# Self-attention scores and values as three passes of high and low operands, with the side work moved

### What does this kernel compute?

```
qkv = einsum('bsh,ph->bsp', layernorm(x), weight_qkv)     # 4 groups x (4 q + k + v) x 128
scores = where(causal, einsum('bsgqd,btgd->bgqst', q, k) / sqrt(128), min)
out = einsum('bgqst,btgd->bsgqd', softmax(scores), v)
x = x + einsum('bse,he->bsh', out, weight_proj)
```

### What does the change do?

Scores and values become three float32r products each. Queries, keys, values and turned probabilities are kept as a high part, which ScalarE rounds on its way out of PSUM, and a low part, which VectorE subtracts (`low_chain`, `low_values`, `low_turned`); the low part of a turned unit is made one step after the turn. The turned probabilities are packed, so that the columns that a pv product reads lie side by side. The queries are kept for one batch rather than two. `side_work` has other steps for the chains: q3 of a batch is made in that batch's own step 1, no longer in the batch before it, and the prologue has five projections rather than six; outputs come before pv in a step; the values of the next batch are turned in step 15. The raw weights come in by pieces in buffers that the low parts then take over. The diff, cut to its core:

```diff
 def side_work(b, first, last):
-    plan = {6: ["k"], 7: ["v"], 8: ["q0"], 10: ["q1"], 11: ["vt"], 12: ["q2"], 14: ["q3"]}
+    plan = {1: ["q3"], 7: ["k"], 9: ["v"], 11: ["q0"], 13: ["q1"], 15: ["q2", "vt"]}
     if b == BATCH - 1 and last:
-        plan = {18: ["y0", "y1", "y2", "y3"]}
+        plan = {1: ["q3"], 18: ["y0", "y1", "y2", "y3"]}
     if b > 0 or not first:
-        plan[2], plan[3], plan[4] = ["y0"], ["y1"], ["y2", "y3"]
+        plan[3], plan[4], plan[5] = ["y0"], ["y1", "y2"], ["y3"]
     return plan
...
             score, done = b * UNITS + s + 1, b * UNITS + s - 1
             if s < UNITS and score < BATCH * UNITS + (not last):
                 ops.append(("score", score))
-            if b == 0 and UNITS // 2 <= s < UNITS // 2 + QPG:
-                ops.append(("split_out", s - UNITS // 2))
-            if b == BATCH - 1 and s < NPROJ and not last:
-                ops.append(("split_in", s))
-            ops += [("chain", c, (b + 1) % BATCH) for c in plan.get(s, []) if c[0] != "y"]
+            if b == 0 and 10 <= s < 10 + QPG:
+                ops.append(("split_out", s - 10))
+            if b == BATCH - 1 and 2 <= s < 2 + NPROJ and not last:
+                ops.append(("split_in", s - 2))
+            ops += [("chain", c, b if c == "q3" else (b + 1) % BATCH) for c in plan.get(s, []) if c[0] != "y"]
+            ops += [("out", int(c[1]), b if s > UNITS else b - 1) for c in plan.get(s, []) if c[0] == "y"]
             if s <= UNITS + 1 and done % TOK_TILES == 0 and (done >= TOK_TILES or not first):
                 ops.append(("pv", done // TOK_TILES - 1))
             if s <= UNITS and (done >= 0 or not first):
                 ops.append(("turn", done))
-            ops += [("out", int(c[1]), b if s > UNITS else b - 1) for c in plan.get(s, []) if c[0] == "y"]
...
-PROLOGUE = [(0, ()), (1, ()), (2, range(4, 8)), (3, ()), (4, range(8, 12)), (5, range(12, 16))]
+PROLOGUE = [(0, ()), (1, ()), (2, range(4, 8)), (3, ()), (4, range(8, 16))]
...
         xl = sba("xl", [P, KC, BATCH * SEQ], F32R)
-        w_raw = sba("w_raw", [P, KC, NPROJ * P])
...
+        with ExitStack() as come:
+            w_raw = come.enter_context(nc.sbuf_tensor("w_raw", [P, KC, NPROJ * P], F32))
+            wo_raw = come.enter_context(nc.sbuf_tensor("wo_raw", [P, QPG, HID], F32))
         wl = sba("wl", [P, KC, NPROJ * P], F32R)
-        woh = sba("woh", [P, QPG, HID], F32R)
         wol = sba("wol", [P, QPG, HID], F32R)
-        q_t = sba("q_t", [P, 2, QPG, SEQ])
-        k_t = sba("k_t", [P, 2, SEQ])
+        qh = sba("qh", [P, QPG, SEQ], F32R)
+        ql = sba("ql", [P, QPG, SEQ], F32R)
+        kh = sba("kh", [P, 2, SEQ], F32R)
+        kl = sba("kl", [P, 2, SEQ], F32R)
         v_t = sba("v_t", [P, SEQ])
-        v_s = sba("v_s", [P, 2, TOK_TILES, D])
-        probs = sba("probs", [P, 4, SEQ])
-        pt = sba("pt", [P, TOK_TILES, SEQ])
+        vh = sba("vh", [P, 2, TOK_TILES, D], F32R)
+        vl = sba("vl", [P, 2, TOK_TILES, D], F32R)
+        pth = sba("pth", [P, 4 * TOK_TILES - 3, P], F32R)
+        ptl = sba("ptl", [P, 4 * TOK_TILES - 3, P], F32R)
+        probs_all = sba("probs", [P, TOK_TILES * (TOK_TILES + 1) // 2 * P])
+        probs = [probs_all[:, i * (i + 1) // 2 * P:(i + 1) * (i + 2) // 2 * P] for i in range(TOK_TILES)]
         ah = sba("ah", [P, QPG, SEQ], F32R)
+        with ExitStack() as come:
...
-                pe.matmul(ps[:, S_BANK + u % 2, 0:w], q_t[:, b % 2, h, i * P:w], k_t[:, b % 2, 0:w],
-                          start=False, stop=True, skip_group_check=True).then_inc(s_s, 1)
+                for q, kk in ((qh, kh), (qh, kl), (ql, kh)):
+                    ins = pe.matmul(ps[:, S_BANK + u % 2, 0:w], q[:, h, i * P:w], kk[:, b % 2, 0:w],
+                                    start=False, stop=True, skip_group_check=True)
+                ins.then_inc(s_s, 1)
...
-                if n >= 2:
-                    pe.wait_ge(s_q, n - 1)
+                if n == 3:
+                    pe.wait_ge(s_q, 2)
+                elif n >= 2:
+                    pe.wait_ge(s_ql, n // 2)
...
-                            pe.wait_ge(s_q, N_QKV * g + NPROJ * (u // UNITS) + 3 + unit_of(u)[1])
+                            pe.wait_ge(s_ql, head_ready(g, u // UNITS, unit_of(u)[1]))
...
-                        pe.wait_ge(s_te, turns_done(g, t) - 1)
+                        pe.wait_ge(s_tl, turns_done(g, t) - 1)
...
-                        pe.wait_ge(s_te, turns_done(g, t))
+                        pe.wait_ge(s_tl, turns_done(g, t))
                         for j in reversed(range(TOK_TILES)):
-                            ins = pe.matmul(ps[:, O_BANK + h % 2, j * P:], v_s[:, b % 2, j, :], pt[:, j, j * P:],
-                                            start=(j == TOK_TILES - 1), stop=True, skip_group_check=True)
+                            for v, p in ((vh, pth), (vl, pth), (vh, ptl)):
+                                ins = pe.matmul(ps[:, O_BANK + h % 2, j * P:], v[:, b % 2, j, :],
+                                                p[:, 4 * j:3 * j + TOK_TILES, :].rearrange("p i n -> p (i n)"),
+                                                start=(j == TOK_TILES - 1 and (v, p) == (vh, pth)), stop=True,
+                                                skip_group_check=True)
                         ins.then_inc(s_pv, 1)
...
-                    ins = act.copy(k_t[:, b % 2, :], src)
+                    ins = act.copy(kh[:, b % 2, :], src)
...
-                    ins = act.mul(q_t[:, b % 2, name, :], src, ATT_SCALE)
+                    ins = act.mul(qh[:, name, :], src, ATT_SCALE)
...
+            def low_chain(piece, b, bank, value):
+                dve.wait_ge(s_q, value)
+                src = ps[:, G_BANK + bank, :]
+                if piece == 0:
+                    ins = dve.tensor_tensor(kl[:, b % 2, :], src, kh[:, b % 2, :].bitcast(F32), ALU.subtract)
+                else:
+                    h = PROJ_ORDER[piece]
+                    ins = dve.scalar_tensor_tensor(ql[:, h, :], src, ATT_SCALE, qh[:, h, :].bitcast(F32), ALU.mult,
+                                                   ALU.subtract)
+                ins.then_inc(s_ql, 1)
+            def low_values(b, bank, value):
+                dve.wait_ge(s_te, value)
+                dve.tensor_tensor(vl[:, b % 2, :, :], ps[:, T_BANK + bank, :].rearrange("p (j d) -> p j d", j=TOK_TILES),
+                                  vh[:, b % 2, :, :].bitcast(F32), ALU.subtract).then_inc(s_tl, 1)
...
+                if b in (1, 2):
+                    low_chain(2 * b, 0, 0, 2 * b + 1)
+                for t in range(b * TOK_TILES, (b + 1) * TOK_TILES):
+                    low(t)
+                if b == 1:
+                    low_chain(3, 0, 1, 4)
...
+            def low_turned(g, op, t):
+                if op[0] == "turn":
+                    i = op[1] % TOK_TILES
+                    dve.wait_ge(s_te, turns_done(g, t) + 1)
+                    dve.tensor_tensor(ptl[:, i:4 * i + 1:3, :],
+                                      ps[:, T_BANK + (1 + t) % 2, 0:(i + 1) * P].rearrange("p (j n) -> p j n", n=P),
+                                      pth[:, i:4 * i + 1:3, :].bitcast(F32), ALU.subtract).then_inc(s_tl, 1)
+                else:
+                    low_values(op[2], (1 + t) % 2, turns_done(g, t) + 1)
...
+                    if lag and (op[0] in ("score", "pv") or (place == LAST and op[0] == "turn" and op[1] >= N_UNIT - 2)):
+                        for turn in lag:
+                            low_turned(g, *turn)
+                        lag = []
+                    if op[0] == "turn":
+                        lag.append((op, t))
+                    elif op[0] == "chain" and is_chain(op):
+                        if op[1] != "v":
+                            low_chain(piece_of(op[1]), op[2], c % 2, N_QKV * g + N_PRE + k + 1)
+                    elif op[0] == "chain":
+                        lag.append((op, t))
...
```

More of the change, by code:

```diff
@@ L62 @@
 START_CROSS = ([(("moments",), (2, 6)), (("roots",), (2, 8)), (("queries",), (3, 2))]
-               + [(("first_t", kind, which, item), (3, 5 + n // 2)) for n, (kind, which, item) in enumerate(FIRST_TURNS)]
-               + [(("first_s", u), (3, 9 + u // 2)) for u in range(16)])
+               + [(("first_t", kind, which, item), (3, 8 + n // 2)) for n, (kind, which, item) in enumerate(FIRST_TURNS)]
+               + [(("first_s", u), (3, 10 + u // 2)) for u in range(16)])
 def attention_steps(first, last):
@@ L88, in attention_steps @@
                 ops.append(("turn", done))
-            ops += [("out", int(c[1]), b if s > UNITS else b - 1) for c in plan.get(s, []) if c[0] == "y"]
             ops += start[1:]
     return ops
-PROLOGUE = [(0, ()), (1, ()), (2, range(4, 8)), (3, ()), (4, range(8, 12)), (5, range(12, 16))]
+PROLOGUE = [(0, ()), (1, ()), (2, range(4, 8)), (3, ()), (4, range(8, 16))]
+N_PRE = len(PROLOGUE)
 def is_chain(op):
@@ L125, in chains_done, with lows_of, head_ready, last_use @@
```

(97 more changed lines are left out.)

6 lines of the change are left out of this document (3 added, 3 removed).

### What does the profiler show before the change?

The page is one execution under the profiler, slowest core; times in us unless marked ns, Lnnn a source line. Parts: engine busy times, 40 slices in busy tenths (PEclk is TensorE's granted clock), DMA queues, the critical chain, the costliest instruction groups (busy, mean ns, idle before and its releaser), DMA issues.

```text
span 1871.9 us, 26543 instructions
## 1 busy us (share of the span) xinstructions
PE 1808.5 (97%) x9769; PEld 1290.2 (69%) x9769; DVE 1061.0 (57%) x2125; ACT 980.5 (52%) x2045; POOL 290.2 (16%) x831
## 2 busy tenths in 40 slices
PE   5999999999999999999899999999999999999998
PEld 4677677777777777765444444444389999999997
DVE  7433434343433434355587888879554247667666
ACT  3533444444443444433488888888742136666651
POOL 1000000000000000014145453543111500000015
PEclk9999999999999999999999999999979999999999
DMA  4100000000100000000000007000010448778756
GB/s 146 34 1 1 23 1 34 1 1 23 34 1 1 23 1 1 1 7 6 1 1 7 1 15 259 1 1 1 1 49 30 162 142 293 274 271 305 266 162 227
DMA packets 73375, 131.49 MB, mean 70 GB/s; under 512 B 4512, under 2 KB 35232, under 8 KB 73248
## 3 DMA queue, kind: packets, MB, share of 16 engines
q1 hardware_dynamic: 68128, 113.01, 17.3%
q0 software_dynamic: 5120, 16.78, 2.7%
HBM read 96.75 MB, written 33.03 MB: 69 GB/s over the span
## 4 chain that ended last, share of the span: by engine, by line
PE 85%; DVE 7%; ACT 6%; issue 1%; DMA 0%; POOL 0%
PE ps L152 38%; PE ps L158 11%; PE ps L1055 8%; PE ps L1273 8%; PE ps L1156 6%; PE ps L977 6%; PE ps L1136 4%; DVE xmax L1573 3%; PE ps L1146 2%; ACT xp L1400 2%; ACT o_t L1407 1%; PE ps L1209 1%; ACT k L1350 1%; DVE nmax L1546 1%; DVE probs L1554 1%
## 5 line engine op out<-in xcount | busy, mean ns | idle before, releaser
L1573 DVE TENSOR_REDUCE xmax<-ps 128x1 f32<-128x512 f32 x512 | 324.6, 683 | 72.6 <-PE ps L1136 69.9
L1400 ACT ACTIVATE xp<-ps 128x512 f32<-128x512 f32 x512 | 281.3, 613 | 55.9 <-PE ps L1146 55.7
L1332 ACT ACTIVATE probs<-ps,nmax 128x128 f32<-128x128 f32 (+3 forms) x256 | 135.3, 528 | 290.3 <-DVE nmax L1546 289.3
L1546 DVE TENSOR_REDUCE nmax<-ps 128x1 f32<-128x128 f32 (+3 forms) x256 | 124.8, 488 | 231.0 <-PE ps L977 229.8
L977 PE MATMUL ps<-k_t,q_t 128*128 128x128 f32 (+3 forms) x512 | 194.7, 462 | 0.0
L1136 PE MATMUL ps<-k,q 64*128 64x512 f32 x496 | 190.8, 452 | 3.4 <-DVE xmax L1573 3.2
L1146 PE MATMUL ps<-q3m,k 64*128 64x512 f32 x512 | 191.6, 452 | 2.1 <-ACT xp L1400 2.1
L1136 PEld LDWEIGHTS ps<-k,q 64*128 64x128 f32 x496 | 78.7, 184 | 130.5 <-DVE xmax L1573 47.3
L1055 PE MATMUL ps<-pt,v_s 128*128 128x128 f32 (+3 forms) x512 | 157.3, 451 | 2.8 <-ACT pt L1370 2.0
L158 PE MATMUL ps<-ident,probs 128*128 128x128 f32 x704 | 125.2, 282 | 23.8 <-DVE probs L1511 15.4
L158 PEld LDWEIGHTS ps<-ident,probs 128*128 128x128 f32 x704 | 89.9, 144 | 75.4 <-issue 40.7
(11 more groups left out here) (179 smaller groups left out, 3356.1 us busy)
## 6 DMA issues: line engine op xcount, KB each, us to landing
w_raw<-in_w_t SPq DMA_DIRECT2D x56, 704.0 KB, 6.0
w_raw<-in_w_t SPq DMA_DIRECT2D x28, 768.0 KB, 5.8
rows_x<-w_raw SPq DMA_DIRECT2D x1, 9984.0 KB, 30.3
mixed<-rows_x SPq DMA_DIRECT2D x39, 256.0 KB, 4.3
rows_y<-y_s SPq DMA_DIRECT2D x39, 256.0 KB, 5.4
w_raw<-in_w_qkv_t SPq DMA_DIRECT2D x4, 1536.0 KB, 6.7
res<-in_x SPq DMA_DIRECT2D x4, 1024.0 KB, 12.2
w_raw<-in_w_proj_t SPq DMA_DIRECT2D x4, 1024.0 KB, 5.2
```

Source lines behind the costliest of these rows:

```text
L1332: act.activation(probs[:, u % 4, 0:w], ps[:, S_BANK + u % 2, 0:w], ACT.Exp, bias=nmax[:, u % 4:u % 4 + 1], accum_out=rsum[:, u % 4:u % 4 + ...
L1400: act.activation(xp[:, kv % 2, h, t, :], ps[:, XST + BANKS[n], :], ACT.Exp, scale=X_SCALE).then_inc(s_xe, 1)
L1546: dve.tensor_reduce(nmax[:, u % 4:u % 4 + 1], ps[:, S_BANK + u % 2, 0:w], AX_X, ALU.max, negate=True).then_inc(s_max, 1)
L1573: dve.tensor_reduce(xmax[:, slot, i, h:h + 1], ps[:, bank, :], AX_X, ALU.max, negate=True).then_inc(s_xmax, 1)
```

### How fast was the old version?

| | |
|---|---|
| median of three runs | 1870.38 us (1868.79 to 1870.91) |
| the profiled execution, its time and its span | 1873.66 us, 1871.9 us |
| busy over the span: PE, PEld, DVE, ACT | 97%, 69%, 57%, 52% |
| chain that ended last: PE, DVE, ACT | 85%, 7%, 6% |
| scores (L977): matmul instructions, busy | 512, 194.7 us |
| values (L1055): matmul instructions, busy | 512, 157.3 us |
| one DVE operation on 128x512 from PSUM (L1607) | 691 ns |
| granted TensorE clock, mean of the span | 0.988 |

### What was expected?

The prediction took TensorE's work to bound self-attention: 1870 us, less 45 for cheaper score and pv products, plus 10 for waits and prologue low parts, gives 1835 us, range 1816 to 1872.

### What happened to the run time?

Change in run time: +0.24%.

The changed kernel takes 1874.5 us (1871.85 to 1878.69, 18 runs), and the kernel before, run beside it, 1870.32 us (1868.79 to 1872.42, 18 runs). The ratio is 1.0024 with an interval of 1.0017 to 1.0032, so it is slower by 0.24%, some 4 us.

What follows compares the result with a forecast made beforehand.

Steps and rivals of the forecast that it cites:

- That TensorE sets the time where the change acts: Self-attention: TensorE is busy 763.78 of 770 us, VectorE has 315.04 us of work, so what TensorE spends is the time.
- That low parts cost 10 us, since chains in alternate steps cover them,: Self-attention: VectorE gets 190 us more, 505 of 770; alternate-step chains cover its queue, 10 us allowed for waits and prologue.
- That the prologue's low parts fit into the same 10 us: Prologue: its low parts share the 10 us allowed for waits in steps without a chain.
- That the moved chains are the same work: Chains moved to other steps: the same work, with no term of their own in the sum.
- The last batch,: End of self-attention: no term of its own; the saving was counted alike over all 64 heads.
- The gain of the products: Scores and pv in self-attention: three float32r products save 0.45 and 0.25 us a head, 45 us over 64 heads.
- The way to the other side that I named,: 128-wide products: at float32's price three cost 0.69 rather than 0.33, 46 us in all, kernel 1878 us; slower given 0.16.

### Why was the prediction wrong?

The forecast was 1835 us, 35 less than before; measured was 1874.5, 4 more. The main cause: the low parts of queries, keys, values and turned probabilities, which VectorE makes ahead of what TensorE waits for, cost 30.7 us. With them left out, and TensorE's matmuls unchanged in number, type and shape, the kernel took 1843.8 us. They eat what the cheaper products give: with float32 products put back into the changed kernel it took 1906.0 us, 31.5 more.

The profiled executions, up to the start of the last unit of self-attention, leave out what varies behind it: 887.8 us before, 890.9 after, 858.6 without the low parts, 917.0 with float32 products. So there the low parts cost 32.3 us and the products give 26.1. If the terms simply add, the rest of the change (moved chains, packing, the order of the prologue) comes to a gain of 3 us: 15.0 gained in the 14 batches between the first and the last, 2.2 gained in the first, 5.0 lost ahead of the first score and 9.2 in the last batch. No run has the new order with neither low parts nor new products, so this last division is worked out and not shown.

- **That TensorE sets the time where the change acts** was right for the kernel before, idle for 6 of 770 us. It was no longer so after, where it is idle for 32 of 770 us, and the prediction carried the old bound over.
- **That low parts cost 10 us, since chains in alternate steps cover them,** is the step that failed most: 30.7 us were measured, three times as much. The added work itself was right: 190 us forecast, and the low parts of the trace add up to 189.7 (neighbouring operations overlap, so VectorE's busy time over the span grew by 156). What was wrong was to take VectorE's share of the window (505 of 770 us forecast, 468 measured) for a sign that the work is covered. In a step without a chain TensorE has scores and a turn, about 1 us, while VectorE has the low part of a query, a maximum, a reciprocal, a weighing and the low part of the values: 0.69, 0.41, 0.15, 0.29 and 0.68 us, 2.01 us from 465.03 to 467.04 in the timeline. The queue is in order and the turns have two banks, so the turn that needs the bank of the values stands behind all of it: 1.60 us in each batch. Without low parts this turn still waits 0.74 us behind the maximum and the weighing. Over the 14 batches TensorE was idle for 27.9 us after, 11.6 without low parts and 6.2 before.
- **That this wait could be scheduled away** was my own next theory, and it fell too. With the values turned one step earlier the wait was 1.46 us in place of 1.60 and the kernel 3 us faster; with them projected and turned among the chains of steps 1 to 5 it took 1874.7 us, with waits of 14.2 us at other turns between 200 and 700 us where 16.0 had stood at the values. Only the removal of VectorE's work shortened a batch by more than 0.2 us, from 51.9 to 50.5 us. Another order of chains may do better; two did not.
- **That the prologue's low parts fit into the same 10 us** was wrong. The first score starts 9.4 us later though one projection of some 2.75 us had left. VectorE stood 2.17 us and then 3.13 us for projections whose low parts came ahead of the norm of later tokens. With the low parts of the first keys and of q1 moved back the first score came 7.35 us earlier, up to 2.7 of them by a higher granted clock (0.97 and not 0.88 up to there), and the kernel took 1871.9 us, 2.6 less; with the values' step moved as well, 1867.4 us.
- **That the moved chains are the same work** put the new order at nothing, and it has prices of its own: losses at the two ends, and a gain in the 14 batches between the first and the last. There, with float32 products in the new order, TensorE was busy 725.4 us and not 740.9, with as many matmul instructions. Most of that is a wait that the old order had and the view counts as busy: 42 of 56 pv products stood for ScalarE's copy of the unit just turned and took 2.26 us, behind a score that took 0.83, where the one that was read for the forecast took 2.16 behind 0.70. Without low parts the 14 batches are 39.8 us shorter than before, 0.71 us a head, and 0.70 were forecast of the products; that match is luck, since 0.44 of it comes from the products and the rest from elsewhere.
- **The last batch,** which the prediction took to be like the others, took 11.9 us more than before, 9.1 without the chain that was moved there. TensorE was idle for 15.3 us in it (7.6 before), and the granted clock was 0.90 (0.94 before). In the timeline of TensorE and VectorE in the changed kernel, one wait stands out:

```profile
839.62 6.69 DVE L1633 TENSOR_SCALAR xn<-res,mv,rstd 128x512 f32<-128x512 f32 x4
...
847.84 0.87 PE L178 MATMUL ps<-ident,probs 128*128 128x128 f32 x3 [5.07 <-DVE ptl L1652]
```

  In the kernel before, the longest such wait there was 3.11 us. The run without low work still waits 4.79 us at this place, so low parts have little to do with it; VectorE was held up there beside GpSimd (see the last section). That run took 60.2 us for the last batch against 64.7, so low parts explain 4.5 us of it.
- **The gain of the products** was of the right kind and mis-sized: 45 us forecast, 31.5 measured in the whole time and 26.1 in self-attention. pv was right, 0.25 us a head forecast and 0.24 measured. The scores gave some 0.2 us a head and not 0.45. One part of the miss shows in the rows: I took 0.23 us for every 512-wide float32r product, and the one behind the bfloat16 mask product takes 0.31 us, so the three are 0.78 and not 0.69. The first of the three costs 0.08 us more at 384 and 256 columns too (0.26 against 0.17 behind 467.68 us, 0.20 against 0.12 behind 464.99) and 0.03 at 128, some 0.27 us a head in all. Four passes for a float32 product is also what the Trainium skill says (FP8 and Floating Point Precision, TensorE Precision Notes); the trace agrees, with 0.92 us beside 0.23 for one float32r product at 512 columns.
- **The way to the other side that I named,** narrow float32r products at float32's price, did not happen, though its time, 1878 us, is close to the measured one (46 us on top of 1835 would have been 1881). The 128-wide ones start 0.11 to 0.12 us apart. The time ended on that side by another road.

### What carries over to other kernels?

When one engine is busy 99% of the time and work is moved from it to the engine that frees its banks, do not compare shares over the stretch: write down, for the emptiest step between two turns of a ring of banks, what each engine has to do in it, in queue order. To price such a trade before tuning the order, run it with the added work turned into bare signals and, apart from that, with the old form of the products; here these two runs gave 30.7 and 31.5 us, while two new orders tried without that knowledge gave 3 us and nothing. And divide both by stretches before pricing one product with them: 5.5 of the 31.5 us lay where the products had no part. A low part that waits for a projection belongs behind everything in its queue that does not need that projection.

### What did the hardware show beside that?

- One VectorE operation on 128x512 between SBUF tiles, 527 ns at its shortest and 537 ns in the median, took 5244 ns in the last batch (839.62 to 844.86). GpSimd was clearing large tiles at that time; the timeline of GpSimd after:

```profile
837.14 3.52 POOL L813 MEMSET kc<- 128x4096 f32 x1 [30.57 <-ACT qh L1374]
840.60 3.52 POOL L814 MEMSET xq<- 128x4096 f32 x1
```

  It is so in the kernel before as well, with other operations of VectorE beside the same clearing, and TensorE waited 3.11 us for the first of them:

```profile
835.63 3.51 POOL L775 MEMSET kc<- 128x4096 f32 x1 [25.70 <-ACT q_t L1326]
835.93 3.50 DVE L1554 TENSOR_SCALAR probs<-probs,rinv 128x512 f32<-128x512 f32 x1
...
839.48 1.12 PE L158 MATMUL ps<-ident,probs 128*128 128x128 f32 x4 [3.11 <-DVE probs L1554]
```

  So GpSimd does play a part where the diff acts. The Trainium skill (SBUF — State Buffer, SBUF: two separate sides) says that VectorE and GpSimd share a pair of ports as an exclusive lock: whichever of a GpSimd operation and a VectorE operation that needs the pair starts first holds it, and the other fully blocks. The lengths of these operations agree with that; no run here took the clearing away, and none shows that these VectorE operations need the pair. In this kernel the delay comes on top of a VectorE queue that already holds TensorE back.
- A lead won early may not reach the end. The kernel with the altered prologue led by 7.4 us at the last unit of self-attention and by 1.9 us at the end of the span, with a granted clock of 0.85 rather than 0.92 between 1340 and 1430 us. What lies behind self-attention took 981.0 to 987.7 us in eight profiled executions.
